# A graph network with a mixture of experts: norm, residual and gate in one block, and a gate that takes four tiles a step

**Profile.** The page is one execution under the profiler, slowest core; times in us unless marked ns, Lnnn a source line. Parts: engine busy times, 40 slices in busy tenths (PEclk is TensorE's granted clock), DMA queues, the critical chain, the costliest instruction groups (busy, mean ns, idle before and its releaser), DMA issues. The chain is left out here.

```text
span 1832.5 us, 36589 instructions
## 1 busy us (share of the span) xinstructions
PE 1572.5 (86%) x11144; PEld 1180.6 (64%) x11145; DVE 1157.9 (63%) x4362; ACT 959.6 (52%) x1958; POOL 963.9 (53%) x1040
## 2 busy tenths in 40 slices
PE   0229999999999898999999999966888839999996
PEld 0216666666666797856655565655777738998995
DVE  6588888788787477712333444246889956566663
ACT  0555555555555456623443222137988827667773
POOL 5727677777777103377777777712133232333332
PEclk9999999999999998999999999988999959999998
DMA  7646566666566101498999999646400021111110
GB/s 242 176 153 214 191 208 210 209 210 209 201 206 200 57 0 41 171 324 306 311 312 320 318 333 330 225 154 228 154 35 32 33 79 32 50 42 46 52 46 14
DMA packets 152578, 305.72 MB, mean 167 GB/s; under 512 B 26115, under 2 KB 108005, under 8 KB 144654
## 3 DMA queue, kind: packets, MB, share of 16 engines
q1 hardware_dynamic: 104370, 191.99, 30.0%
q0 software_dynamic: 41744, 105.90, 18.3%
q10 hardware_dynamic: 6348, 6.40, 1.1%
HBM read 212.02 MB, written 99.68 MB: 170 GB/s over the span
## 5 line engine op out<-in xcount | busy, mean ns | idle before, releaser
L1164 POOL DMA_INDIRECT grows<-table_dram,gsrc x680 | 657.8, 967 | 246.2 <-issue 215.2
L1098 PE MATMUL ps<-table,adj 128*128 128x512 f16 x2842 | 706.1, 381 | 4.2 <-PEq L1309 4.2
L1098 PEld LDWEIGHTS ps<-table,adj 128*128 128x128 f16 x2842 | 389.6, 142 | 166.2 <-issue 8.2
L855 ACT ACTIVATE adj<-ps 128x490 f16<-128x490 f32 (+1 forms) x390 | 223.5, 573 | 179.0 <-PE ps L840 174.6
L1862 ACT ACTIVATE hf<-ps,b1f,unscale 128x256 f32<-128x256 f32 (+1 forms) x424 | 234.0, 562 | 117.4 <-PE ps L1833 102.2
L1833 PE MATMUL ps<-xt_hi,fw_parts 128*128 128x256 f16 (+1 forms) x1696 | 255.8, 274 | 5.5 <-DVE xt_lo L1876 5.3
L827 DVE TENSOR_SCALAR oh_k<-iota_k,keyrem 128x246 f16<-128x246 f16 x780 | 237.8, 309 | 0.0
L1894 DVE SCALAR_TENSOR_TENSOR h_lo<-hf,beta,h_hi 128x256 f16<-128x256 f32 (+1 forms) x424 | 190.1, 481 | 68.9 <-ACT h_hi L1857 63.2
L826 DVE TENSOR_SCALAR oh_r<-iota_r,keyrem 128x128 f16<-128x128 f16 x780 | 214.1, 277 | 25.8 <-PE ps L840 20.8
L1047 PE MATMUL ps<-grows,oh_g 128*128 128x512 f16 x680 | 166.5, 379 | 18.2 <-DMA grows<-table_dram,gsrc 18.2
L1833 PEld LDWEIGHTS ps<-xt_hi,fw_parts 128*128 128x128 f16 x1696 | 162.8, 99 | 26.0 <-DVE xt_lo L1876 5.4
(11 more groups left out here) (353 smaller groups left out, 2222.1 us busy)
## 6 DMA issues: line engine op xcount, KB each, us to landing
adj_dram<-adj SPq DMA_DIRECT2D x30, 1568.0 KB, 6.2
adj<-adj_dram SPq DMA_DIRECT2D x30, 1568.0 KB, 8.5
cv_raw<-fwd SPq DMA_DIRECT2D x64, 256.0 KB, 5.3
...
```

The lines of the kernel that those rows point to most:

```text
L855: act.activation(m.adj[:, q % 3, d0:d0 + wide, :].rearrange("r d c -> r (d c)"), m.ps[:, n % 3, 0:wide * NT], ACT.Copy).then_inc(a.s_adj, 1)
L1098: last = pe.matmul(acc, adj[:, :, c], table[:, c, :], start=c == 0, stop=c == NT - 1)
L1164: pool.indirect_dma_start(m.grows[:, n % GR, j, :], None, m.table_dram, bass.IndirectOffsetOnAxis(ap=m.gsrc[:, g, part * BT + j:part * BT ...
```

**Old kernel.**

| | us |
|---|---|
| median of 3 runs | 1837.3 |
| lowest and highest | 1831.63 and 1837.44 |
| the profiled execution | 1834.32 |
| its span, by which all positions below are given | 1832.5 |
| norm and residual, to the end of its block | 1212 to 1272.6 |
| gate, to the experts' first load | 1272.6 to 1500.2 |
| experts | 1500.2 to 1832.5 |

**Computes.**

```python
x = x + gnn(layernorm(x), edges)     # two graph convolutions, batch norm after each,
                                     # at the end relu(batchnorm(h) + layernorm(x))
xf = layernorm(x)
H = gelu(xf @ W1 + b1)               # 256 -> 1024, exact gelu
probs = softmax(H @ Wg + bg)         # 8 experts
e = argmax(probs)                    # one expert for each row
x = x + probs[e] * (H @ Wd[e] + bd[e])
```

**Patch.**

- **One block.** `finish_gnn` no longer makes a block; it returns five functions (`lead`) that the gate's block calls at the head of each engine's list. Each takes a table `beside` of things to do after its n-th group or pair. By these GpSimd copies pairs 0 and 1 after groups 4 and 5, TensorE turns them after pairs 16 and 18, ScalarE makes their `xt_hi` after group 6 and VectorE their `xt_lo` after pair 22. VectorE makes `wg` after pair 23 and not at the end. GpSimd's constants come ahead of the norm. SyncE begins to load `wd` when TensorE has read all of `agg2`. TensorE's first hidden unit waits for `wg`, for `w1` and for the last residual; GpSimd's copy of pair 2 waits for all 49 normed tiles.
- **Four tiles a step.** 13 steps, twelve with four tiles and one with one. Matmuls, gelus and splits have 512 columns; `hf` has a ring of four units instead of eight. TensorE turns the two pairs of the next quad after units 1 and 4, into two banks; `ranks` (of quad i - 2) and `logits` (of quad i - 1) stand at the end of the step. `place` (quad i - 3) follows unit 0 on VectorE and `choose` (quad i - 2) unit 1. The logits have one bank instead of two.
- **GpSimd's help.** GpSimd makes `h_hi` of units 2 and 5, ScalarE of the other six, VectorE of none.
- **The experts** have buffers and semaphores of their own; SyncE loads `bd` there, behind the rows of the first pair.

```diff
-        finish_gnn(nc, m, args)
-        if upto < 6: return m
-        ffn(nc, m, args)
+        ffn(nc, m, args, finish_gnn(nc, m, args))
...
+    def sync(sp):
...
         sp.dma_start(m.w1[:, :, :, :].rearrange("p n h c -> p n (h c)"), m.w1_dram.rearrange("n p f -> p n f")).then_inc(gw.s_w1, 16)
+        sp.wait_ge(s_h, len(pairs))
...
+        for q in range(len(groups)):
+            normalise(q)
+            if q in beside:
+                beside[q]()
+            if q + AHEAD < len(groups):
+                affine(q + AHEAD)
...
+        pe.wait_ge(s_wg, 1)
+        pe.wait_ge(gw.s_w1, 16)
+        pe.wait_ge(s_x1, len(pairs))
...
+QT, HFR = 4, 4
+POOL_HIGH = (2, 5)
...
+            lead.gpsimd(pool, {4: lambda: copy(0), 5: lambda: copy(1)})
+            pool.wait_ge(m.s_normed, NT)
+            for p in (2, 3):
+                copy(p)
+            for i in range(NQ):
+                for half in range(2):
+                    high(i, POOL_HIGH[half])
+                    scatter(2 * (i - 3) + half)
+                    copy(2 * i + (4 + half))
...
+                hidden(i, par, n, between)
+                if n is None or n >= 2:
+                    ranks(i - 2, par, QT, n)
                 if n is None or n >= 1:
-                    logits(pe, i - 1, 1 - par, 2)
+                    logits(i - 1, 1 - par, QT)
+            lead.tensor(pe, {16: lambda: transpose(0, 0, 2), 18: lambda: transpose(1, 1, 2)})
...
+                for h in range(KH):
+                    act.wait_ge(u.up, i * KH + (h + 1 + 2 * KH))
+                    act.wait_ge(u.split, i * KH + (h + 1))
+                    act.activation(hf[:, h % HFR, 0:wide], m.ps[:, h % UB, 0:wide], ACT.Gelu, bias=m.b1f[:, h:h + 1],
+                                   scale=m.unscale[:, 0:1]).then_inc(u.gelu, 1)
+                    if h == 0:
+                        act.wait_ge(u.done, i + 1)
+                    else:
+                        high(h - 1)
+            lead.scalar(act, {6: first})
...
+                for h in range(KH):
+                    if h in POOL_HIGH:
+                        dve.wait_ge(u.own, i * len(POOL_HIGH) + (POOL_HIGH.index(h) + 1))
+                    else:
+                        highs += 1
+                        dve.wait_ge(u.hi, i * (KH - len(POOL_HIGH)) + highs)
+                    dve.scalar_tensor_tensor(h_lo[:, par, h, 0:wide], hf[:, h % HFR, 0:wide], m.beta[:, h:h + 1], h_hi[:, par, h, 0:wide],
+                                             ALU.mult, ALU.subtract).then_inc(u.split, 1)
+                    if h in (2, 5) and (h - 2) // 3 < to_come(n):
+                        half = (h - 2) // 3
+                        xt_low(2 * i + (2 + half), 1 - par, half, 2 if n is None else min(2, tiles(n + 1) - 2 * half))
+                    if h == 0 and (n is None or n >= 3):
+                        place(dve, i - 3, 1 - par, QT)
+                    if h == 1 and (n is None or n >= 2):
+                        choose(dve, i - 2, par, QT)
+            lead.vector(dve, {22: first})
```

More of the change, by code:

```diff
@@ L1534, in finish_gnn @@
     gw = m.gw
[L1535 to L1608, removed]
@@ new lines, in vector @@
+        for g in range(len(pairs) + 1):
+            if g < len(pairs):
+                residual(g)
+            if g >= 1:
+                stats(g - 1)
+            if g >= 4 and g % 2 == 0:
+                shifts(g // 2 - 2)
+            if g in beside:
+                beside[g]()
+            if g == len(pairs) - 2:
+                logit_weights()
+        for q in range((len(pairs) - 1) // 2 - 1, len(groups)):
+            shifts(q)
+        dve.reciprocal(m.rows[:, :, C + 1], rs3[:, :])
@@ L1937, in gate @@
     tb2 = take("tb2", [1, NEXP], F32)
[L1938 removed]
     m.probs = take("probs", [P, NT], F32)
[L1940 to L1941 removed]
+    take = Place(m, m.ff_at + 8192)
+    xt_hi, xt_lo = take("q_xt_hi", [P, 2, KC, QT * P], F16), take("q_xt_lo", [P, 2, KC, QT * P], F16)
+    hf = take("q_hf", [P, HFR, QT * P], F32)
+    h_hi, h_lo = take("q_h16_hi", [P, 2, KH, QT * P], F16), take("q_h16_lo", [P, 2, KH, QT * P], F16)
+    assert take.next <= m.ring_at + 24576
+    tq, tw = (hf[0:1, q, :].rearrange("a (e t) -> a e t", t=64) for q in range(2))
+    u = hidden_semaphores(m, "quad")
     S = m.sem
@@ new lines, in hidden @@
+            def hidden(i, par, n, between):
+                wide = (QT if n is None else tiles(n)) * P
+                for h in range(KH):
+                    if h == 0:
+                        pe.wait_ge(u.xt, i * 2 + (4 if n is None else 2 + -(-tiles(n) // 2)))
+                    pe.wait_ge(u.gelu, i * KH + (h + 1))
+                    half, at = divmod(h * P, 512)
+                    for q, (w, x) in enumerate(((0, xt_hi), (1, xt_hi), (0, xt_lo))):
+                        for k in range(KC):
+                            last = pe.matmul(m.ps[:, h % UB, 0:wide], m.w1[:, 2 * k + half, w, at:at + P], x[:, par, k, 0:wide],
+                                             start=q == 0 and k == 0, stop=q == 2 and k == KC - 1)
+                    last.then_inc(u.up, 1)
+                    if h in between:
+                        between[h]()
@@ L2140, in _ @@
+            place(dve, NQ - 1, (NQ - 1) % 2, tiles(NQ - 1))
             dve.tensor_copy(padi[:, :], run[0:1, :]).then_inc(s_pads, 1)
```

387 lines of the change are left out of this document (240 added, 147 removed).

**After the run.** Change in run time: -1.8%.

| | before | changed |
|---|---|---|
| median, us | 1836.6 (1831.6 to 1837.4, 4 runs) | 1802.6 (1800.9 to 1803.5, 4 runs) |
| profiled execution, us | 1834.3 | 1802.8 |
| its span, us | 1832.5 | 1801.0 |
| ratio of the times | | 0.982 (0.980 to 0.984) |

The change saves 34 us by the medians and 31.5 by the two spans. The landmarks of both traces cut these 31.5 us into the terms of the forecast (before: the earlier trace rows).

A forecast was written before the change was run, and what follows sets the result against it. VectorE was taken to bound the gate, with TensorE the bound after the change. Savings of 27.8 (quads) and 5.8 (merge), less 0.2 (tail) and 1.0 (`bd`), make 32.4; 1834.3 - 32.4 = 1802 us, range 1794 to 1818.

The forecast's parts named there:

- VectorE bounds the gate before: Gate before the change: VectorE's work fills 8.1 us of a pair step, TensorE alone would need 6.8.
- TensorE becomes the bound at 13.5 us a quad: Gate's quads: TensorE 13.5 us, VectorE 9.9, ScalarE 12.1 at most; quads 1 to 11 save 27.8 us; chance 0.57.
- No loss on VectorE from GpSimd's help: Gate's quads: GpSimd's two casts do not slow VectorE, whose eight `h_lo` take 5.4 us.
- the other end of 2.0: Gate's quads: VectorE stands still during both GpSimd casts, 1.2 to 2.0 us a quad.
- the 0.9 us of slack: End of a quad: VectorE's chain takes 12.6 of 13.5 us, leaving 0.9 us spare.
- the second case: Rival for the quads: VectorE's chain still ends a quad, each 1.1 us longer, 1814 us in all; chance 0.27.
- GpSimd's cast at 0.62 to 1.02: Gate's quads: each GpSimd cast of 512 columns takes 0.62 us, 1.02 at most.
- the slower rival: Rival for the quads: GpSimd's second cast is late; at 5.6 us a cast, 1838 us and more; chance 0.03.
- The merge, 5.8: Norm, residual and gate in one block: quad 1 starts at 1287.3 instead of 1293.09, 5.8 us saved.
- The tail, 0.2 lost: Last step to `padi`: 16.8 to 17.0 us instead of 16.8, 0.2 us lost.
- GpSimd's scatters end inside SP's 14.3 us: Gate's end: scatters end 7 us after `padi` instead of 3, plus landing, still within SP's 14.3 us for pad rows.
- `bd`, 1 us lost: Experts: loading `bd` between the first and second pair of row loads costs 1 us, between 0 and 4.

The follow-up runs named there:

- run 7: Kernel before the change, pairs and blocks kept, with VectorE's three casts a pair step moved to GpSimd: 1823.1 us, ratio 0.994.
- run 1: Changed kernel with `q_xt_lo` ahead of `h_lo` of unit 5 on VectorE in each quad: 1797.6 us, ratio 0.979.
- runs 3 and 4: Changed kernel with GpSimd's two casts a quad moved to ScalarE, 1813.0 us, and to VectorE, 1824.4 us.
- run 5: Changed kernel with norm and residual in a block of their own again, run twice: 1814.7 and 1812.1 us, ratio 0.988 both times.
- run 6: Changed kernel with the load of `bd` behind all four pairs of row loads: 1803.5 us, ratio 0.983.
- runs 2, 8 and 9: Changed kernel: `place` before `choose` in tail, 1800.9 us; scatter wait moved to SP's next block, 1802.8; first plus `q_xt_lo` before `h_lo` 5, 1795.6; all three, 1793.7.

**Why the prediction was right.**

1802 us was forecast, 1802.6 measured. The mechanism held: the gate was bound by VectorE, the quads moved the bound to TensorE, and that gave most of the gain. That the sum came within 1 us is in part luck, since errors of both signs met: 4.5 us lost at the block's end, which it put at nothing, against 1.7 and 1.9 better than forecast in the last step and the experts.

- *VectorE bounds the gate before.* Shown: taking its casts away saved 12.1 us without touching TensorE's work (run 7).
- *TensorE becomes the bound at 13.5 us a quad.* Right. Quads 3 to 9 took 13.8 each, the last one 12.6, all eleven 13.52. Two errors cancelled here: without the wait the eleven are 13.14 each (run 1), not 13.5, and `q_xt_lo` added 0.45 in seven of them.
- *No loss on VectorE from GpSimd's help*, the value taken for `h_lo` in a row (5.4 us for eight). Wrong: eight took 7.2 (895 ns each), near the other end of 2.0. Of the 1.8, runs 3 and 4 give 0.74 to the two casts. The forecast was saved by the 0.9 us of slack that the second case had counted, and because only 0.9 of the loss stands in the chain to `q_xt_lo`; 0.45 us a quad came through. So the second case held in kind, and in size 3 to 4 us instead of 12 (run 1).
- *GpSimd's cast at 0.62 to 1.02.* Wrong: 1.56 (1.59 at the longest). The nearest row was a plain cast to 32-bit numbers; this one multiplies by a number per partition and writes float16. It stayed far under the 5.6 of the slower rival, and runs 3 and 4 show that GpSimd is the right place for it all the same.
- *The merge, 5.8.* 6.4 by the spans, 5.9 to 7.0 by run 5. The norm's end moved by 1.4 us, not by 3.0, and by only 0.5 from its own start. One pair of traces is not enough for that, though: from its start to its end the norm takes 53.6 to 55.7 us in the four with a block of its own, and 55.2 to 56.7 in the ten with the merged block, 1.5 more in the mean. So about half of the 3.0 hid in the ring. Two errors cancelled here too: TensorE was through with the first step at 1285.0 instead of 1287.0, and then waited 1.64 us for `q_xt_lo` instead of 0.3.
- *The tail, 0.2 lost.* 1.5 gained. The last `h_lo` ended 7.6 us into the step, not 8.4, and what stands behind it took 7.7 instead of 8.4 to 8.6.
- *GpSimd's scatters end inside SP's 14.3 us.* This is the step that failed. The 14.3 us were not SP's alone: before the change GpSimd was already the last at the block's end, by 0.2 us, so there was nothing for later scatters to hide in. They ended 8.2 us behind `padi`, 1.2 later than taken, and the 10.6 us from there to the first load (5.2 for landing, 4.1 for the `DRAIN`, 1.3 between and behind) had no price in the sum. It cost 4.5 us; runs 2, 8 and 9 took all of it back.
- *`bd`, 1 us lost.* Nothing (run 6). The 0.9 us gained behind the first load is within what profiles differ by there: 330.8 to 332.4 us in 14 traces.
